# Order of the first sixteen value groups on TensorE and ScalarE, written out by hand

## The diff under test

The two tables go. TensorE's list and ScalarE's list are written out for the first sixteen groups, and a loop gives the later ones. On ScalarE a root stands behind the drain of an earlier group. On TensorE, tiles 1 to 4 are transposed ahead of groups 1, 3, 7 and 11 (before: 1, 4, 9 and 12), and each later tile between the two groups of the tile before it (before: tile 5 ahead of group 14, and tile t ahead of the first group of tile t-2). Three runs of products of the identity with itself, 36, 14 and 14 of them, written to a PSUM bank that nothing reads, stand ahead of groups 0, 1 and 2. VectorE takes tiles 0 to 5 one by one, and only from tile 6 on the statistics one tile ahead (before: from tile 4). The rows of the attention band (`kernel_row`) are formed at tiles 8 to 11 (before: 6 to 9).

```diff
--- before.py
+++ after.py
@@ -46,11 +46,6 @@
           (0, 512, 256), (1, 512, 256), (2, 512, 256), (3, 0, 256), (3, 256, 256), (3, 512, 256),
           (0, 768, 256), (1, 768, 256), (2, 768, 256), (3, 768, 256)]
 VORDER += [(t, gq * 512, 512) for t in range(4, NT) for gq in range(2)]
-
-TGROUP = [0, 1, 4, 9, 12, 14] + [16 + 2 * (t - 6) for t in range(6, NT)]
-
-RGROUP = [0, 0, 2, 5, 9, 12, 14] + [16 + 2 * (t - 7) for t in range(7, NT)]
-
 
 def groups_of(t):
 
@@ -313,14 +308,35 @@
                             start=(b == 0), stop=(b == PB - 1))
                     mm.then_inc(s_f2, 1)
 
+            def warm(n):
+
+                for _ in range(n):
+                    pe.matmul(pb[5][:, 0:128], id_sb[:, :], id_sb[:, :], start=True, stop=True)
 
             pe.wait_ge(s_id, 1)
-            for _ in range(44):
-                pe.matmul(pb[5][:, 0:128], id_sb[:, :], id_sb[:, :], start=True, stop=True)
-            for i in range(len(VORDER)):
-                if i in TGROUP:
-                    transposes(TGROUP.index(i))
+            warm(44)
+            transposes(0)
+            warm(36)
+            values(0)
+            transposes(1)
+            warm(14)
+            values(1)
+            warm(14)
+            values(2)
+            transposes(2)
+            for i in range(3, 7):
                 values(i)
+            transposes(3)
+            for i in range(7, 11):
+                values(i)
+            transposes(4)
+            for i in range(11, 16):
+                values(i)
+            for t in range(4, NT):
+                values(2 * t + 8)
+                if t + 1 < NT:
+                    transposes(t + 1)
+                values(2 * t + 9)
             attend(0)
             attend(1)
             project(0)
@@ -380,11 +396,11 @@
             v.wait_ge(s_i0, 1)
             v.tensor_scalar(id_sb[:, :], i0[:, :], 0.0, None, op0=ALU.is_equal).then_inc(s_id, 1)
 
-            for t in range(4):
+            for t in range(6):
                 stats(t)
                 normalise(t)
-            stats(4)
-            for t in range(4, NT):
+            stats(6)
+            for t in range(6, NT):
                 if t + 1 < NT:
                     stats(t + 1)
                 normalise(t)
@@ -440,17 +456,39 @@
             sc.wait_ge(s_one, 1)
             sc.activation(pre_sb[:, :], one_sb[:, :], AF.Ln)
             rstd(0)
-            for i in range(len(VORDER)):
-                if i in TGROUP and i == 0:
-                    xn_out(0)
-                for t in range(1, NT):
-                    if RGROUP[t] == i:
-                        rstd(t)
-                if i in TGROUP and i > 0:
-                    xn_out(TGROUP.index(i))
+            xn_out(0)
+            rstd(1)
+            value_out(0)
+            xn_out(1)
+            rstd(2)
+            value_out(1)
+            value_out(2)
+            xn_out(2)
+            value_out(3)
+            rstd(3)
+            for i in range(4, 7):
                 value_out(i)
-                if 20 <= i < 28 and i % 2 == 0:
-                    kernel_row((i - 20) // 2)
+            xn_out(3)
+            for i in range(7, 10):
+                value_out(i)
+            rstd(4)
+            value_out(10)
+            xn_out(4)
+            for i in range(11, 15):
+                value_out(i)
+            rstd(5)
+            value_out(15)
+            for t in range(4, NT):
+                value_out(2 * t + 8)
+                if t == 5:
+                    rstd(6)
+                if 5 <= t < NT - 2:
+                    rstd(t + 2)
+                if t + 1 < NT:
+                    xn_out(t + 1)
+                value_out(2 * t + 9)
+                if 8 <= t < 12:
+                    kernel_row(t - 8)
             for c in range(4):
                 att_even(c)
             sc.wait_ge(s_small, 16)
```

## The program it belongs to

```python
xn = (x - mean) / sqrt(var + 1e-5)
v = xn @ input_weights.T                       # 8 heads of 128
dist = k - q - off[h]
probs = exp(-0.5 * (dist / std[h]) ** 2) / (std[h] * sqrt(2 * pi))
attended = einsum('hqk,bhkd->bhqd', probs, v)  # std 1, 2, 4, 8
y = x + attended @ output_weight.T + relu(xn @ w1 + b1) @ w2 + b2
```

## Where the time went without the edit

| | before |
|---|---|
| median of the runs | 607.59 us (606.68 to 608.36) |
| the profiled execution | 606.83 us |
| its span, slowest core | 605.3 us (cores: 603.5 to 605.3) |
| PE busy | 586.2 us (97%) |
| ACT busy | 144.3 us (24%) |
| DVE busy | 171.3 us (28%) |
| L233, value products, idle before | 7.4 us, of it 4.8 for ACT xn L416 |
| L220, transpositions, idle before | 1.7 us, for DVE xntm L361 |

### One profiled run, no edit

The page is one execution under the profiler, slowest core; times in us unless marked ns, Lnnn a source line. Parts: engine busy times, 40 slices in busy tenths (PEclk is TensorE's granted clock), DMA queues, the critical chain, the costliest instruction groups (busy, mean ns, idle before and its releaser), DMA issues.

```text
span 605.3 us, 7757 instructions; the slowest of 8 cores (603.5 to 605.3 us)
## 1 busy us (share of the span) xinstructions
PE 586.2 (97%) x2956; PEld 285.4 (47%) x3004; DVE 171.3 (28%) x314; ACT 144.3 (24%) x247; POOL 62.2 (10%) x56
## 2 busy tenths in 40 slices
PE   5799999999999999999999999999999999999997
PEld 4565456554444444444444444444444444444443
DVE  5477605543202120303021121303031211213043
ACT  2457643110141213030312112030302122120300
POOL 8001109960000000000000000000000000000000
PEclk8789999999999999999999999999999999999999
DMA  8990448109970000710900044072000000212033
GB/s 181 260 319 8 62 78 118 23 4 154 153 108 1 0 1 0 111 29 2 139 0 1 0 63 77 1 101 39 1 0 1 0 2 0 84 56 104 36 138 141
DMA packets 17827, 39.31 MB, mean 65 GB/s; under 512 B 1152, under 2 KB 1152, under 8 KB 17792
## 3 DMA queue, kind: packets, MB, share of 16 engines
q0 software_dynamic: 12752, 29.36, 27.3%
q1 hardware_dynamic: 5040, 9.46, 4.3%
HBM read 51.40 MB, written 8.39 MB: 99 GB/s over the span
## 4 chain that ended last, share of the span: by engine, by line
PE 95%; DMA 2%; issue 1%; DVE 1%; ACT 1%; DVEq 0%; ACTq 0%; POOL 0%; POOLq 0%
PE pb L309 36%; PE pb L291 36%; PE pb L233 9%; PE pb L272 9%; PE pb L254 2%; DMA win_sb<-wint 2%; PE pb L220 1%; ACT xn L416 1%; DVEq L344 0%; DVE st L343 0%; DVE xntm L361 0%; ACTq L411 0%; DVE acc L403 0%; POOL acc L151 0%; DVE nw L353 0%
## 5 line engine op out<-in xcount | busy, mean ns | idle before, releaser
L309 PE MATMUL pb<-w2p,hid 128*128 128x512 bf16 x1004 | 222.4, 379 | 1.0
L291 PE MATMUL pb<-xn,w1p 128*128 128x512 bf16 x1003 | 222.2, 379 | 1.1
L403 DVE TENSOR_TENSOR acc<-pb,acc 128x512 f32<-128x512 f32 x128 | 88.5, 691 | 353.5 <-PE pb L309 353.5
L461 ACT ACTIVATE hid<-pb,small_sb 128x512 bf16<-128x512 f32 x128 | 87.9, 687 | 354.8 <-PE pb L291 354.8
L309 PEld LDWEIGHTS pb<-w2p,hid 128*128 128x128 bf16 x1024 | 100.1, 98 | 120.9
L291 PEld LDWEIGHTS pb<-xn,w1p 128*128 128x128 bf16 x1024 | 100.0, 98 | 121.0
L233 PE MATMUL pb<-win_sb,xn 128*128 128x512 bf16 (+1 forms) x336 | 66.3, 358 | 7.4 <-ACT xn L416 4.8
L272 PE MATMUL pb<-wout_sb,att 128*128 128x512 bf16 x249 | 54.9, 379 | 0.4
L233 PEld LDWEIGHTS pb<-win_sb,xn 128*128 128x128 bf16 x336 | 34.2, 104 | 33.3 <-issue 8.1
L272 PEld LDWEIGHTS pb<-wout_sb,att 128*128 128x128 bf16 x256 | 24.9, 98 | 29.6
L201 POOL TENSOR_TENSOR acc<-acc,b_sb 128x1024 f32<-128x1024 f32 x16 | 36.9, 2342 | 0.0
(11 more groups left out here) (33 smaller groups left out, 89.1 us busy)
## 6 DMA issues: line engine op xcount, KB each, us to landing
w1p<-w POOLq DMA_DIRECT2D x4, 2048.0 KB, 17.4
w2p<-w POOLq DMA_DIRECT2D x4, 2048.0 KB, 18.1
out<-acc SPq DMA_DIRECT2D x32, 256.0 KB, 2.3
acc<-xp POOLq DMA_DIRECT2D x15, 512.0 KB, 24.0
win_sb<-wint POOLq DMA_DIRECT2D x4, 512.0 KB, 14.9
wout_sb<-woutt POOLq DMA_DIRECT2D x1, 2048.0 KB, 18.2
acc<-xp SPq DMA_DIRECT2D x1, 512.0 KB, 3.4
xh<-xp POOLq DMA_DIRECT2D x1, 512.0 KB, 34.1
```

Source lines behind the costliest of these rows:

```text
L291: mm = pe.matmul(pb[4 + g1 % 4][:, :], w1p[p % 2][:, col:col + 128], xn[:, dc * TOK + c * 512:dc * TOK + (c + 1) * 512], start=(dc == 0), ...
L309: mm = pe.matmul(pb[g2 % 4][:, :], hid[i % 2][:, b * 512 + tt * 128:b * 512 + (tt + 1) * 128], w2p[p % 2][:, b * 1024 + gq * 512:b * 1024 ...
L403: v.tensor_tensor(dst, pb[g2 % 4][:, :], dst, op=ALU.add).then_inc(s_fin, 1)
L461: sc.activation(hid[i % 2][:, b * 512:(b + 1) * 512], pb[4 + g1 % 4][:, :], AF.Relu, bias=small_sb[:, blk:blk + 1]).then_inc(s_relu, 1)
```

## Measured

Change in run time: +0.38%.

The changed kernel takes 609.62 us (median), the kernel before 607.58 us. The ratio is 1.0038, 95% interval 1.0027 to 1.0050: slower by 0.38%. The profiled execution took 610.41 us, with a span of 608.9 us on its slowest core, core 7.

The account below looks back on a forecast made before the run. TensorE was taken to bound the kernel, waiting too where the change acts. A gain of 3.3 us less 1.9 gave -1.4; half a chance of a 1.5 us clock loss made it -0.7, so 606.9 us, range 604.0 to 609.2.

Parts of the forecast that it names:

- The wait for tile 6: Root of tile 6 behind the drain of group 18: TensorE waits about 3 us before tile 6's transposition, inside the 44.6.
- The lead of one group: Later tiles: copy needs some 0.25 us beyond 2.11, new order covers 2.18; about 0.2 us for each of nine tiles, 1.9 us.
- the gain ahead of tile 6: First group of tile 6 near 44.6 instead of 48.81, two transpositions less done by then (0.9): about 3.3 us won.
- some 28: Work in us put into the 37 us between group 0 and tile 6's first group before; the rest waits and low clock.
- the clock, half a chance of 1.5 us: Half a chance that the 3 us wait for tile 6 lowers the clock for a stretch, 1.5 us; total then -0.7.
- The unread products held the clock: First groups: unread products should hold TensorE's clock at 2.4 GHz; part of the early gain, no size of its own.

## Review

### Why the prediction was wrong

The forecast was 606.9 us, no change or a small gain, in a range of 604.0 to 609.2; measured were 609.62 us, slower by 0.38% (ratio 1.0038, 1.0027 to 1.0050). It was the sum of a gain of 3.3 us ahead of tile 6, a loss of 1.9 us in the later tiles, and half a chance of a fall of TensorE's clock. It named the right mechanisms and sized two of them wrongly.

**The main cause.** ScalarE works its list in order, and the change puts the root of tile 6 (the step between a tile's variance and its normalisation) behind the drain of value group 18. On the slowest core its variance was ready at 39.13 us, the root began at 42.31, the normalised tile was there at 44.54, and TensorE stood idle 3.05 us for it; on four of the eight cores its clock then fell to 1.2 GHz (granted 0.50 from 45 to 48.5 us on the slowest). With that one root moved ahead of the drain of group 17, the wait fell to about 1.0 us, the clock held behind it on all cores, and the kernel took 606.47 us, 0.9986 of the kernel before (0.9977 to 0.9995): 3.1 us less than the change, more than its whole loss of 2.0 us. The Trainium skill says in "PSUM — Partial Sum Buffer", section "Engine vs sequencer instructions", that the queues of ScalarE and VectorE are strictly first in, first out; the trace agrees, since the root waited 3.2 us (42.31 - 39.13) with its input ready.

**The wait for tile 6 was foreseen** at about 3 us; measured 3.05 to 3.14, and the forecast had it inside its 3.3 us. So the wait itself is not what the forecast had wrong; it was wrong in what stood against the wait.

**The lead of one group was foreseen** at 0.2 us for each of nine tiles, 1.9 us in all. In the changed kernel a tile takes 4.09 us against 3.90, since the root stands between the drain and the copy that TensorE waits for. Over the nine tiles that is 1.73 us. The forecast's size was right, but it named the short lead, and not the root ahead of the copy, as the reason, which makes the right size partly luck: with those roots formed one tile earlier, and the lead still one group, the tiles were back at 3.90 us, and the kernel took 608.07 us, 1.5 us less. That is the second part of the loss, and it doesn't overlap the first: with both repairs the kernel took 604.35 us, 0.995 of the kernel before (0.9935 to 0.9965).

**The step that failed first: the gain ahead of tile 6, put at 3.3 us.** It was read from the slowest core of one execution before, core 4, which began the first group of tile 6 at 48.81 us; the others were there up to 2 us sooner, the median core at 47.67. About 1.3 us of that core's lateness was a fall of its clock behind a wait of 2.00 us (three groups in 4.07 us, against 2.78 on the cores without a fall there), which four of the eight cores had. After the change the median core began that group at about 46.5 (its next transposition at 48.2, less one group of 1.73), and had two transpositions, 0.9 us, less behind it: a gain of 0.3 us (47.67 - 46.5 - 0.9), clock losses included; from the three cores on which the clock never fell (46.03) it is 0.7. On core 4 itself the gain was 1.9 us, since the new order was stepped through too fast as well: there tile 3's transposition came at 23.66 us, forecast 22.9, and the first group of tile 6 at 46.03, forecast 44.6. The early gain was therefore too small to pay for the later tiles. The forecast also put "some 28" us of work into the 37 us before; at full clock sixteen groups of 0.87, four of 1.73 and eight transpositions of 0.45 make 24.4.

**The step that failed second: the clock, half a chance of 1.5 us, entered as 0.7.** It fell behind the wait for tile 6 on four of eight cores, so half a chance was right for one core. It cost 1.3 to 2.8 us there (transpositions of tiles 6 and 7 5.2 to 6.7 us apart, not 3.9). But the time is that of the slowest of eight cores. In 13 executions the cores' spans had medians of 604.95 us at a mean clock of 1.000, 606.7 at 0.997, 607.7 at 0.994 and 609.9 at 0.992, and the slowest core was never one at 1.000. For the slowest core the chance had to be counted as nearly one, and the size as near the largest of eight draws. Set against that, the kernel before had falls of the clock as well: its slowest core lay 1.1 us above the median core (605.85 and 604.75), that of the changed kernel 1.6 us (608.1 and 606.5). So the wider spread is some 0.5 us of the loss. As an estimate from these numbers, -0.3 for the early gain, 1.7 for the later tiles and 0.5 for the spread make 1.9 us, near the 2.0 measured; the first step carries most of the miss.

**The unread products held the clock, and it paid nothing that can be seen.** The forecast gave part of its gain to them. With them the clock was at 2.4 GHz (granted 1.00) from 11 to 18.5 us on the slowest core; without them it was granted 0.60 there on the slowest core, and the kernel took 609.85 us, 1.0039 of before (1.0026 to 1.0052), no different from 1.0038. Tile 3's transposition came only 0.4 us sooner with them (23.55 us against 23.91, medians of the cores). The likely reason, which no run tests, is that its data lands late: on the slowest core VectorE waited 2.06 us for the tile, until 19.95.

What stays open is which of the other new places bring the 0.5% that is left when both repairs are made: the first groups, VectorE's order and the rows of the attention band moved together, and no run takes them apart. Nor did a run move the root of tile 4, which waited 1.96 us behind a drain with its input ready (28.27 - 26.31), so that TensorE stood idle 1.96 us for that tile on every core.

### What to carry to other kernels

Where a list is written out by hand, look at the place where it hands over to the loop: a short step that feeds another engine, put behind a drain, inherits the drain's wait. Here a low clock among waits for data cost nothing that shows in the time, while one behind a wait, ahead of a stretch without waits, cost 1.3 to 2.8 us. On eight cores, read gains from the median core as well as the slowest, and count a random loss as the worst of eight, before the change as well as after.

### What the runs showed of the hardware

A wait of TensorE for 3.05 to 3.14 us between two stretches of work at the full clock was followed by a granted clock of 1.2 GHz on four cores of one execution and not on the other four, with the same program and the same wait; with the later roots moved it was four of eight as well, and without the unread products six. Waits of 1.96 to 1.97 us for tile 4 were followed by such a fall on one of eight cores of the changed kernel, four with the root of tile 6 early, two with the later roots moved, five with both, and none without the unread products. In the kernel before it was four of the six cores that waited 2.00 us. Behind the waits of 0.99 to 1.08 us for tile 6, in the two runs with its root early, none of sixteen cores fell. The price in the changed kernel ran from 1.3 to 2.8 us.
